# Moment steps of the linear pass run once for two rounds instead of once a round

## The edit

The small steps act only when their index is odd, and then on two neighbouring slots, twelve columns instead of six. GpSimd's two additions (columns 1 and 4, columns 2 and 5) become one into a tile `halves`. `plain` has four slots instead of two, and ScalarE's row scaling handles two rounds' blocks in odd steps; so do its copies into the stored rows. Turning, evacuating, weighing and storing into the ring each move one round later.

```diff
             def add_halves(n, s):
-
+                if s % 2 == 0:
+                    return
                 pool.wait_ge(s_stats, n + 1)
-                if known(n, 2):
-                    pool.wait_ge(s_var, n - 1)
                 if known(n, 8):
                     pool.wait_ge(s_shift, n - 7)
-                p.tensor_tensor(inner[:, s % 2, :], stats[:, s % 4, :, 2], stats[:, s % 4, :, 5], ALU.add)
-                p.tensor_tensor(both[:, s, :], stats[:, s % 4, :, 1], stats[:, s % 4, :, 4], ALU.add).then_inc(s_both, 1)
+                p.tensor_tensor(halves[:, s - 1:s + 1, :, :].rearrange("p s n h -> p (s n) h"),
+                                two_stats(s)[:, :, 1:3], two_stats(s)[:, :, 4:6], ALU.add).then_inc(s_both, 2)
...
             def variance(n, s):
+                if s % 2 == 0:
+                    return
                 dve.wait_ge(s_both, n + 1)
                 dve.wait_ge(s_square, n + 1)
-                if known(n, 2):
-                    dve.wait_ge(s_std, n - 1)
-                v.tensor_tensor(var[:, s % 2, :], square[:, s % 2, :], inner[:, s % 2, :], ALU.add).then_inc(s_var, 1)
+                if known(n, 4):
+                    dve.wait_ge(s_std, n - 3)
+                v.tensor_tensor(two(var, s), two(square, s), two_halves(s, 1), ALU.add).then_inc(s_var, 2)
...
             def into_rows(i, s):
+                if s % 2 == 0:
+                    return
                 act.wait_ge(s_shift, i + BEHIND + 1)
-                sc.activation(y[:, s, :, AUX + 1], factor[:, (s + BEHIND) % 4, B:rows], ACT.Copy)
-                sc.activation(y[:, s, :, AUX + 2], shift[:, (s + BEHIND) % 4, B:rows], ACT.Copy).then_inc(s_aux, 1)
+                for o in (s - 1, s):
+                    sc.activation(y[:, o, :, AUX + 1], factor[:, (o + BEHIND) % 4, B:rows], ACT.Copy)
+                    sc.activation(y[:, o, :, AUX + 2], shift[:, (o + BEHIND) % 4, B:rows], ACT.Copy).then_inc(s_aux, 1)
 
             def relu(e, s):
+                if s % 2 == 0:
+                    return
                 act.wait_ge(s_shift, e + 1)
-                if known(e, 2):
-                    act.wait_ge(s_eturned, e - 1)
-                for q in range(B):
-                    made = sc.activation(plain[:, s % 2, q, :], stage[:, s, q, 0:D], ACT.Relu, bias=shift[:, s % 4, q:q + 1], scale=factor[:, s % 4, q:q + 1])
-                made.then_inc(s_relu, 1)
+                if known(e, 4):
+                    act.wait_ge(s_eturned, e - 3)
+                for o in (s - 1, s):
+                    for q in range(B):
+                        made = sc.activation(plain[:, o % 4, q, :], stage[:, o, q, 0:D], ACT.Relu, bias=shift[:, o % 4, q:q + 1], scale=factor[:, o % 4, q:q + 1])
+                    made.then_inc(s_relu, 1)
...
-            rounds.run(act, ((EDGE + 9, into_ring, STEPS), (EDGE + 7, evacuate, STEPS), (EDGE + 5, relu, STEPS),
+            rounds.run(act, ((EDGE + 10, into_ring, STEPS), (EDGE + 8, evacuate, STEPS), (EDGE + 5, relu, STEPS),
...
-            rounds.run(pe, ((EDGE + 8, weigh, STEPS), (EDGE + 6, turn, STEPS), (NODE + L, sums, STEPS)))
+            rounds.run(pe, ((EDGE + 9, weigh, STEPS), (EDGE + 7, turn, STEPS), (NODE + L, sums, STEPS)))
```

More of the change, by code:

```diff
@@ L1752, in linear_pass @@
     NORMS = STEPS + A + L + 2
-    stage, plain, plain_t = sb("stage", [P, 8, B, W]), sb("plain", [P, 2, B, D]), sb("plain_t", [P, 2, B, D])
+    stage, plain, plain_t = sb("stage", [P, 8, B, W]), sb("plain", [P, 4, B, D]), sb("plain_t", [P, 2, B, D])
     ring, select = sb("ring", [P, RING * D]), sb("select", [P, 4, T * B, P])
@@ L1757, in linear_pass @@
     stats = sb("stats", [P, 4, rows, 6])
-    gap, square, inner, var = (sb(n, [P, 2, rows]) for n in ("gap", "square", "inner", "var"))
-    both, rstd = sb("both", [P, 8, rows]), sb("rstd", [P, 4, rows])
-    std, ones_inv, factor, shift = sb("std", [P, 2, rows]), sb("ones_inv", [P, 8, rows]), sb("factor", [P, 4, rows]), sb("shift", [P, 4, rows])
+    gap, square, var, std, rstd, factor, shift = (sb(n, [P, 4, rows]) for n in ("gap", "square", "var", "std", "rstd", "factor", "shift"))
+    halves, ones_inv = sb("halves", [P, 8, rows, 2]), sb("ones_inv", [P, 8, rows])
     s_got = [k.lasting_sem(f"{name}_got{s}") for s in range(8)]
@@ L1772, in has_nodes, with two, two_stats, two_halves @@
         return not isinstance(n, int) or 0 <= n - BEHIND < STEPS
+    def two(tile, s, slots=4):
+        return tile[:, s % slots - 1:s % slots + 1, :]
+    def two_stats(s):
+        return stats[:, s % 4 - 1:s % 4 + 1, :, :].rearrange("p s n f -> p (s n) f")
+    def two_halves(s, h):
+        return halves[:, s - 1:s + 1, :, h]
+    assert NORMS % 2 == 0 and BEHIND % 2 == 0
     with nc.Block() as block:
@@ L1837, in subtract_halves @@
             def subtract_halves(n, s):
+                if s % 2 == 0:
+                    return
                 dve.wait_ge(s_stats, n + 1)
-                if known(n, 2):
-                    dve.wait_ge(s_square, n - 1)
-                v.tensor_tensor(gap[:, s % 2, :], stats[:, s % 4, :, 1], stats[:, s % 4, :, 4], ALU.subtract).then_inc(s_gap, 1)
+                if known(n, 4):
+                    dve.wait_ge(s_square, n - 3)
+                v.tensor_tensor(two(gap, s).rearrange("p s n -> p (s n)"), two_stats(s)[:, :, 1], two_stats(s)[:, :, 4], ALU.subtract).then_inc(s_gap, 2)
             def variance(n, s):
+                if s % 2 == 0:
+                    return
                 dve.wait_ge(s_both, n + 1)
                 dve.wait_ge(s_square, n + 1)
-                if known(n, 2):
-                    dve.wait_ge(s_std, n - 1)
-                v.tensor_tensor(var[:, s % 2, :], square[:, s % 2, :], inner[:, s % 2, :], ALU.add).then_inc(s_var, 1)
+                if known(n, 4):
+                    dve.wait_ge(s_std, n - 3)
+                v.tensor_tensor(two(var, s), two(square, s), two_halves(s, 1), ALU.add).then_inc(s_var, 2)
             def invert(n, s):
+                if s % 2 == 0:
+                    return
                 dve.wait_ge(s_std, n + 1)
@@ L1853, in invert @@
                     dve.wait_ge(s_factor, n - 3)
-                v.reciprocal(rstd[:, s % 4, :], std[:, s % 2, :]).then_inc(s_rstd, 1)
+                v.reciprocal(two(rstd, s), two(std, s)).then_inc(s_rstd, 2)
             def scale(n, s):
+                if s % 2 == 0:
+                    return
                 dve.wait_ge(s_rstd, n + 1)
@@ L1863, in scale @@
                     dve.wait_ge(s_aux, n - BEHIND - 3)
-                v.tensor_tensor(factor[:, s % 4, :], rstd[:, s % 4, :], ones_inv[:, s, :], ALU.mult).then_inc(s_factor, 1)
+                v.tensor_tensor(two(factor, s), two(rstd, s), two(ones_inv, s, 8), ALU.mult).then_inc(s_factor, 2)
             def offset(n, s):
+                if s % 2 == 0:
+                    return
                 dve.wait_ge(s_factor, n + 1)
-                v.scalar_tensor_tensor(shift[:, s % 4, :], both[:, s, :], -0.5, factor[:, s % 4, :], ALU.mult, ALU.mult).then_inc(s_shift, 1)
+                v.scalar_tensor_tensor(two(shift, s), two_halves(s, 0), -0.5, two(factor, s), ALU.mult, ALU.mult).then_inc(s_shift, 2)
             def choose(i, s):
@@ L1893, in root @@
             def root(n, s):
+                if s % 2 == 0:
+                    return
                 act.wait_ge(s_var, n + 1)
-                if known(n, 2):
-                    act.wait_ge(s_rstd, n - 1)
-                sc.activation(std[:, s % 2, :], var[:, s % 2, :], ACT.Sqrt, bias=k.eps[:, 0:1], scale=1.0 / D).then_inc(s_std, 1)
+                if known(n, 4):
+                    act.wait_ge(s_rstd, n - 3)
+                sc.activation(two(std, s), two(var, s), ACT.Sqrt, bias=k.eps[:, 0:1], scale=1.0 / D).then_inc(s_std, 2)
@@ L1899, in square_gap @@
             def square_gap(n, s):
+                if s % 2 == 0:
+                    return
                 act.wait_ge(s_gap, n + 1)
-                if known(n, 2):
-                    act.wait_ge(s_var, n - 1)
-                sc.activation(square[:, s % 2, :], gap[:, s % 2, :], ACT.Square, scale=D ** 0.5 / 2).then_inc(s_square, 1)
+                if known(n, 4):
+                    act.wait_ge(s_var, n - 3)
+                sc.activation(two(square, s), two(gap, s), ACT.Square, scale=D ** 0.5 / 2).then_inc(s_square, 2)
@@ L1952, in turn @@
                 for q in range(B):
-                    last = t.transpose(bank(k.ps_b, s)[:, q, :], plain[:, s % 2, q, :], k.ident[:, :])
+                    last = t.transpose(bank(k.ps_b, s)[:, q, :], plain[:, s % 4, q, :], k.ident[:, :])
                 last.then_inc(s_eturned, 1)
```

## The computation

```python
h = jnp.maximum(_layernorm(x, axis=-1), 0.0)      # x: 100000 x 128
x = x + _L2_gnn_ref(h, edge_index, edge_weight, W, b)

def _L2_gnn_ref(x, edge_index, edge_weight, W, b):  # 50000 edges
    row, col = (edge_index[0], edge_index[1])
    msgs = edge_weight[:, None] * x[row]
    agg = jax.ops.segment_sum(msgs, col, num_segments=x.shape[0])
    return agg @ W.T + b
```

## The kernel as it stood

| | |
|---|---|
| median of 3 runs | 4607.9 us (4600.47 to 4623.24) |
| profiled execution | 4599.42 us, span 4597.7 us |
| whole span, busy | PE 88%, VectorE (DVE) 80%, ScalarE (ACT) 69%, GpSimd (POOL) 69% |
| linear pass, 3600 to 3700 us, busy us of 100 | PE 92.45, DVE 100.00, ACT 73.04, POOL 85.38 |
| the same stretch | granted TensorE clock 1.00, DMA share 0.89, 207 GB/s |

### One profiled run, no edit

The page is one execution under the profiler, slowest core; times in us unless marked ns, Lnnn a source line. Parts: engine busy times, 40 slices in busy tenths (PEclk is TensorE's granted clock), DMA queues, the critical chain, the costliest instruction groups (busy, mean ns, idle before and its releaser), DMA issues. The chain is left out here.

```text
span 4597.7 us, 128506 instructions
## 1 busy us (share of the span) xinstructions
PE 4061.1 (88%) x29274; PEld 3468.3 (75%) x29275; DVE 3657.5 (80%) x12393; ACT 3192.4 (69%) x9458; POOL 3174.0 (69%) x3407
## 2 busy tenths in 40 slices
PE   2799999899999969888888887999779999879998
PEld 1799999899999967666666665666557777758887
DVE  5799999656666547777777777999879999958887
ACT  0799999644343327666666657999757777678886
POOL 0777777377777746888888874444488888477774
PEclk8799999999999988999989988999989999989999
DMA  1677777689999865556665559999958888879997
GB/s 42 187 247 244 246 244 245 185 236 273 267 270 266 259 182 92 92 92 93 93 92 92 93 79 235 300 300 299 249 119 207 206 206 206 194 194 251 251 247 195
DMA packets 1528950, 904.42 MB, mean 197 GB/s; under 512 B 142413, under 2 KB 1472368, under 8 KB 1528792
## 3 DMA queue, kind: packets, MB, share of 16 engines
q1 hardware_dynamic: 1409623, 745.99, 58.4%
q0 software_dynamic: 119168, 156.70, 20.0%
HBM read 550.85 MB, written 351.47 MB: 196 GB/s over the span
## 5 line engine op out<-in xcount | busy, mean ns | idle before, releaser
L1295 DVE TENSOR_TENSOR select<-lane,place 128x1024 f32<-128x1024 f32 x784 | 954.4, 1218 | 19.7 <-PEq L118 15.0
L635 POOL DMA_INDIRECT sums<-summed,sidx x392 | 645.3, 1646 | 126.5 <-issue 118.5
L1368 POOL DMA_INDIRECT stage<-x,src_col x392 | 442.6, 1129 | 279.7 <-ACT h L1468 140.3
L1801 POOL DMA_INDIRECT stage<-table,src_col x392 | 476.1, 1215 | 100.4 <-issue 100.3
L1638 POOL DMA_INDIRECT stage<-table,src_col x392 | 393.5, 1004 | 152.8 <-issue 147.3
L2021 POOL DMA_INDIRECT stage<-table,src_col x392 | 404.7, 1032 | 131.1 <-issue 129.0
L1527 PE MATMUL ps_c<-ring,select 128*128 x3136 | 479.4, 275 | 0.0
L1736 PE MATMUL ps_c<-ring,select 128*128 x3136 | 478.3, 275 | 0.0
L944 POOL TENSOR_TENSOR x<-x,bias 128x512 f32<-128x512 f32 x196 | 255.3, 1303 | 289.8 <-POOLq L58 289.8
L2085 PEld LDWEIGHTS ps_c<-ring,select 128*128 128x128 f32 x3136 | 382.2, 192 | 94.3 <-issue 94.3
L1692 ACT ACTIVATE ring<-ps_sum,share_col 128x128 f32 (+1 forms) x392 | 122.5, 364 | 432.1 <-PE ps_sum L1722 425.5
(11 more groups left out here) (256 smaller groups left out, 11685.1 us busy)
## 6 DMA issues: line engine op xcount, KB each, us to landing
table<-y SPq DMA_DIRECT2D x390, 264.0 KB
node_x<-table SPq DMA_DIRECT2D x390, 264.0 KB, 4.0
table<-y SPq DMA_DIRECT2D x390, 256.0 KB, 3.2
sums<-zeros SPq DMA_DIRECT2D x195, 264.0 KB
agg<-sums SPq DMA_DIRECT2D x195, 264.0 KB
node_x<-x SPq DMA_DIRECT2D x195, 256.0 KB, 3.0
node_x<-table SPq DMA_DIRECT2D x195, 256.0 KB
res<-x SPq DMA_DIRECT2D x195, 256.0 KB
```

What stands on the lines that cost most here:

```text
L635: pool.indirect_dma_start(out=sums, out_offset=bass.IndirectOffsetOnAxis(ap=sidx[:, s, q:q + 1], axis=0), in_=summed[:, s, q, :], in_offse ...
L1295: return v.tensor_tensor(select[:, slot, :, :], k.lane[:, :].unsqueeze(1).to_broadcast([P, T * B, P]), k.place[:, bass.ds(i * T * B, T * B ...
L1368: pool.indirect_dma_start(out=stage[:, s, q, :], out_offset=None, in_=table, in_offset=bass.IndirectOffsetOnAxis(ap=k.src_col[:, e * B + q ...
L1801: pool.indirect_dma_start(out=stage[:, s, q, :], out_offset=None, in_=table, in_offset=bass.IndirectOffsetOnAxis(ap=k.src_col[:, e * B + q ...
```

## Measured

Run time went up by 1.8%.

The changed kernel takes 4687.94 us (median of 6 runs, 4683.97 to 4706.51) against 4607.65 us before (6 runs, 4600.47 to 4623.24). The ratio is 1.0179, with a 95% interval of 1.0157 to 1.0202: slower; the medians differ by 80.3 us. Forecast were 4700 us and a range of 4655 to 4740.

The account below looks back on a forecast made before the run. VectorE was taken to bound the linear pass, then to wait on a 7.6 us loop against 6.56 for two rounds: 1.0 us more, 94 times, less a few, 92 us, giving 4700 us, range 4655 to 4740.

Parts of the forecast that it names:

- VectorE bounds the pass: Linear pass: VectorE has no free time, busy 100 of 100 us, with a round of 3.28 us from shift to shift.
- pairing its small steps is worth about 35 us: VectorE, linear pass: running five small steps once for two rounds saves some 0.17 us a round, 35 us over 196 rounds.
- The order shift, row scaling, gather, add, var, shift becomes a loop: Linear pass, across engines: scaling even blocks a round later closes a loop once in two rounds, 7.5 to 8.0 us.
- The loop's length: Linear pass: the loop's steps add to 7.5 to 8.0 us, taken as 7.6, against 6.56 for two rounds.
- From shift to the first gather: Start of the loop: 2.06 us to the first pair's scaling end, 0.23 for two more copies, issue 0.16.
- from the first gather to the addition: GpSimd's part of the loop: two gathers and the gap between them, 2.3 to 2.75 us.
- from the addition to var: GpSimd to VectorE in the loop: add and handover, 0.3 us.
- var to shift: VectorE's part of the loop, from the variance step to shift: 2.48 us.
- the handover from ScalarE to GpSimd: In the loop, between the end of row scaling and the gather: issue, 0.16 us.
- 94 times 1.0 us, less a few, 92 us: Linear pass: each two-round loop costs 1.0 us more, 94 times, less a few us at the ends: 92 us.
- The other side: Linear pass: GpSimd's gather does not hold the add back, VectorE's savings stand, about 4573 us; chance of faster 0.10.

## Looking back

### Why the prediction was right

The main cause: the paired row scaling releases the gathered slots of even blocks one round later, and on GpSimd the addition that VectorE waits for stood behind the gather that needs that slot. VectorE, which had been busy almost without a break, then waits at the variance step: 107.5 us from the first finished nodes on, against 6.0 before. With the addition put ahead of the gather, and everything else of the change kept, the kernel took 4581.54 us: 106.4 us less than the changed kernel's 4687.94, and less than the 4611.45 of the kernel before.

- **VectorE bounds the pass, and pairing its small steps is worth about 35 us.** The way of it held, the size only roughly. With the additions ahead of the gather, the paired kernel took 35.5 us less than the unpaired one (4581.54 against 4617.02), and two rounds took 6.18 us instead of 6.56 where VectorE did not wait. But in the profiled executions the time from the pass's first gather to the end fell by only 17.9 us, so the close match of the medians is in part luck.
- **The order shift, row scaling, gather, add, var, shift becomes a loop.** This held. The changed kernel's gather waits 94 times for the row scaling, and var starts 0.09 us after the addition's end. With the scaling and the steps behind it one round later in the kernel before, and nothing paired, it took 4716.07 us; the same with the additions first took 4618.58 us, against 4611.45 before. So it is the late scaling together with that order that costs; neither does so alone, and what pairing's bursts may cost is less than what pairing saves. The Trainium skill's Perfetto Trace Analysis, Sequencer Loop, has an engine's instructions read one after the other, each waiting for its semaphores; the trace agrees, with the addition starting 0.02 us after the second gather's end.
- **The loop's length.** Forecast were 7.6 us, measured 7.67. From shift to the first gather it was 2.48 us (forecast 2.45), from the first gather to the addition 2.23 (2.3 in the sum, 2.75 at most), from the addition to var 0.33 (0.3). Two terms were taken from a kernel almost without waits and came out too low: var to shift took 2.63 us where 2.48 stood, of which 0.09 is select starting 0.17 us after var instead of 0.08; and the handover from ScalarE to GpSimd took some 0.26 us where 0.16 stood (the first two of four scalings, 0.88 us before, end near 3608.06, and the gather starts at 3608.32).
- **94 times 1.0 us, less a few, 92 us.** The loops did come 94 times, at 7.67 - 6.56 = 1.11 us each, or 104 us. The steady part of the pass took 91.1 us more; the stretches ahead of it and behind it were 6.0 and 2.1 us shorter, which leaves the 83.0 us from the first gather to the end. So each loop cost more than forecast, and what came off that sum again was not a few us but 104 - 83.0 = 21 us. The two misses nearly cancelled: that 92 us came so near the 80.3 us between the medians is partly luck.
- **The other side.** It was said that the time would be about 4573 us if the gather did not hold back the add. With the addition ahead of the gather, so that nothing holds it back, the changed kernel took 4581.54 us.

### What to carry to other kernels

When steps are grouped over several rounds, follow the earliest member of the group: everything it releases comes later, by up to the group's length. Then look at what stands behind the wait on that release in the waiting engine's program; here a small addition stood there that the busiest engine needed, and putting it ahead of the waiting gather turned a loss of 1.8% into a gain of 0.7%. Slack along such a chain is counted through the whole loop, across engines, since no single engine's row of waits shows it before the loop closes.

### What the runs showed of the hardware

GpSimd's addition took 0.24 us where VectorE was idle, and 1.00 us where it fell into VectorE's select: with the addition first, it started at 3606.01 and ended at 3607.01, and select ran from 3605.71 to 3606.92. The additions of the changed kernel, all of them between selects, and those of the kernel with the addition first (ns, shortest, median, longest):

```profile
L1819 POOL TENSOR_TENSOR halves<-stats x107: 230/238/249, 3346.3 to 4115.0; 128x24 f32<-128x24 f32 x107
L1819 POOL TENSOR_TENSOR halves<-stats x107: 231/1000/1411, 3338.7 to 3997.4; 128x24 f32<-128x24 f32 x107
```

A gather that started half-way through a select was longer too: 1.46 us in the kernel before, started at 3602.38 with select running from 3601.78 to 3602.99, against 0.95 where no select was running. It depends on where it starts: with the addition first, a gather at 3608.98, 0.02 us after a select, took 0.95 us, and that select 1.27 us. The Trainium skill's SBUF — State Buffer, Who interferes with whom, says that a VectorE instruction with two SBUF inputs contends with a GpSimd instruction that reads SBUF; select has two, and the traces agree with 0.24 against 1.00 us. That a gather is held in the same way because it reads its row numbers from SBUF was not tried.

TensorE's clock fell in some loops of the changed kernel. Busy times in short windows of it (the last three columns: granted clock, DMA share, GB/s):

```profile
3605.00:3606.60 1.60, 0.00 (x0) 0.00 (x0) 1.60 (x9) 0.58 (x5) 0.50 (x1) 1.00 0.30 81
3606.60:3608.00 1.40, 1.35 (x9) 1.13 (x10) 1.40 (x4) 1.40 (x6) 0.00 (x0) 0.92 0.37 107
3608.00:3610.00 2.00, 2.00 (x11) 2.00 (x11) 1.71 (x8) 2.00 (x11) 1.37 (x2) 0.50 0.83 202
```

TensorE did nothing from 3605.00 to 3606.60, worked again, and then was at 0.50, the lower of its two levels (1.2 GHz), though busy all the time; sixteen selection products took 3.06 us there against 2.05 in another round. It cost nothing here: the loop with that stretch took 7.67 us, as did the next one, from var at 3610.88 to var at 3618.55. Nor does it explain the loss: with the row scaling one round later and nothing paired, the clock was 1.00 from 3500 to 3900, and the kernel lost 104.6 us.
